# One straight program for the matrix, activation, vector and sync engines of a four-image transformer kernel; GpSimd keeps its loops

### What is the reference?

```python
h = tok(x, conv_w, conv_b, lin_w, lin_b)      # (4, 3136, 128): shifted 1x1 convolution, 2x2 patches
h = concatenate([h, txt], axis=1)             # (4, 3264, 128)
n = layernorm(h)
Q, K, V = n @ Wq + bq, n @ Wk + bk, n @ Wv + bv        # 8 heads of 16
h = h + softmax(Q @ K.T / 4) @ V @ Wo + bo
q = layernorm(h)
sub = scores of 8 heads x 2 halves x 128 experts
s, idx = top_k(sub, 8)                        # for each half; then the best 8 of the 64 pair sums
indices = idx1 * 128 + idx2                   # 8 heads x 8 rows for each token
x = gelu(q . w_down[indices]) * softmax(best_s)
out = h + sum(x * w_up[indices])
```

### What does the change do?

All engines but POOL now go through the supertiles in Python's own loops, so that each supertile is emitted as code of its own with constants for `s`, `b` and all that is worked out from them. The order of work in the supertiles is the same. With constants, two places that asked `isinstance(at, int)` take the branch for constants: it cuts the rows of a piece load, or of a convolution tap, at the edge of the image. POOL's program (`with pool.Fori(...)`) does not go through this function and stays as it is.

```diff
             supertile(2, 0, 2, True, True, True, True, True, START2, 1, 1, JOBS["piece"])
-            with eng.Fori(3, SUP - 1) as s:
+            for s in range(3, SUP - 1):
                 supertile(s, 0, s, True, True, True, True, True, ONE, s, s + 1, JOBS["piece"] * s + JOBS["text"])
             supertile(SUP - 1, 0, SUP - 1, True, True, True, True, True, LAST, NPIECE - 2, NPIECE - 1, IMAGE_JOBS - 2 * JOBS["piece"])
-            with eng.Fori(1, B - 1) as b:
+            for b in range(1, B - 1):
                 supertile(b * SUP, b, 0, True, True, True, True, True, FIRST, 0, b * IMAGE_UNITS, b * IMAGE_JOBS)
-                with eng.Fori(1, SUP - 1) as s:
+                for s in range(1, SUP - 1):
                     supertile(b * SUP + s, b, s, True, True, True, True, True, ONE, s, b * IMAGE_UNITS + s + 1,
                               b * IMAGE_JOBS + JOBS["piece"] * s + JOBS["text"])
...
             done = (B - 1) * IMAGE_JOBS
-            supertile((B - 1) * SUP, B - 1, 0, True, True, True, True, True, NONE, 0, 0, done)
-            with eng.Fori(1, SUP - 1) as s:
+            for s in range(0, SUP - 1):
                 supertile((B - 1) * SUP + s, B - 1, s, True, True, True, True, True, NONE, 0, 0, done)
```

### What does the profiler show before the change?

How to read it: one execution, slowest core, us unless ns; L and a number is a source line. 1 busy time by engine, 2 the same in 40 slices (tenths; PEclk the granted TensorE clock), 3 DMA queues, 4 the chain that set the end, 5 groups by cost and what they waited for, 6 DMA issues and landing times.

```text
span 8826.9 us, 203567 instructions
## 1 busy us (share of the span) xinstructions
PE 7805.9 (88%) x48139; PEld 3331.1 (38%) x48139; DVE 7542.8 (85%) x36233; ACT 5575.8 (63%) x13872; POOL 6428.5 (73%) x6663
## 2 busy tenths in 40 slices
PE   7899999999998998999899999999998888888873
PEld 4343343333433433433333433433433333333331
DVE  5888888888988888988888888888898888888873
ACT  2666666666666666666566666666666666666652
POOL 2377777777777777777777777777777777777777
PEclk8999999999999999999999999999999999999986
DMA  4244444445434444444634444444453333333332
GB/s 101 69 122 117 118 118 117 118 119 140 114 114 117 116 118 117 119 118 118 147 97 117 119 118 117 117 117 117 129 127 96 111 112 111 111 112 112 110 106 81
DMA packets 579130, 1009.87 MB, mean 114 GB/s; under 512 B 240313, under 2 KB 359036, under 8 KB 577660
## 3 DMA queue, kind: packets, MB, share of 16 engines
q0 software_dynamic: 315392, 856.06, 34.1%
q1 hardware_dynamic: 262396, 138.57, 6.3%
HBM read 948.35 MB, written 45.71 MB: 113 GB/s over the span
## 4 chain that ended last, share of the span: by engine, by line
PE 33%; DVE 26%; POOL 20%; issue 17%; ACT 2%; DVEq 1%; DMA 1%; SPq 0%; ACTq 0%; POOLq 0%
POOL gathered L821 20%; PE bank L1606 9%; DVE mxp L1233 8%; PE bank L1731 6%; PE bank L1762 5%; PE bank L1631 5%; DVE gathered L1167 3%; PE bank L1650 3%; PE bank L1689 2%; DVE shared L1349 2%; DVE xd L1167 2%; DVE shared L1344 2%; DVE p L1368 1%; ACT gathered L956 1%; DVE b L1361 1%
## 5 line engine op out<-in xcount | busy, mean ns | idle before, releaser
L821 POOL DMA_INDIRECT gathered<-in_table,idx x6656 | 6384.0, 959 | 2381.8 <-issue 2025.4
L988 ACT ACTIVATE probs<-bank 128x512 f32<-128x512 f32 x5408 | 3173.4, 593 | 2208.8 <-PE bank L1762 2119.1
L1233 DVE TENSOR_REDUCE mxp<-bank 128x1 f32<-128x512 f32 (+1 forms) x5824 | 3474.5, 634 | 643.8 <-PE bank L1631 580.0
L1631 PE MATMUL bank<-key_stack,query_stack 96*128 96x512 bf16 (+1 forms) x5824 | 2049.8, 373 | 567.8 <-DVE mxp L1233 542.1
L956 ACT ACTIVATE gathered<-gathered,gv 128x128 f32<-128x128 f32 x6656 | 2353.7, 392 | 151.8 <-DVE gv L1215 134.8
L1762 PE MATMUL bank<-query_stack,key_stack 128*128 128x256 bf16 x10816 | 2126.0, 281 | 111.5 <-issue 110.1
L1606 PE MATMUL bank<-gathered,idf 128*128 128x512 f32 x3328 | 1952.9, 673 | 191.4 <-ACT gathered L956 175.0
L1167 DVE CUSTOM_DVE_ANT_0 gathered<-x2c,gathered 128x128 f32<-128x128 f32 x6656 | 1806.7, 279 | 247.6 <-DMA gathered<-in_table,idx 245.4
L1731 PE MATMUL bank<-probs,values 128*32 128x256 f32 x21632 | 1930.5, 404 | 3.5 <-issue 3.2
L1762 PEld LDWEIGHTS bank<-query_stack,key_stack 128*128 128x128 bf16 x10816 | 865.7, 102 | 2101.0 <-issue 1723.1
L1631 PEld LDWEIGHTS bank<-key_stack,query_stack 96*128 96x128 bf16 x5824 | 579.3, 100 | 918.9 <-DVE mxp L1233 800.3
(11 more groups left out here) (161 smaller groups left out, 4658.6 us busy)
## 6 DMA issues: line engine op xcount, KB each, us to landing
gathered<-in_table,idx POOLq DMA_INDIRECT x6656
piece_slab<-in_x SPq DMA_DIRECT2D x36, 560.0 KB
query_stack<-q_parts SPq DMA_DIRECT2D x1248, 16.0 KB
key_stack<-key_cols SPq DMA_DIRECT2D x144, 84.0 KB
q_parts<-qparts SPq DMA_DIRECT2D x52, 192.0 KB
key_cols<-piece_parts SPq DMA_DIRECT2D x42, 168.0 KB
hres<-h_rows SPq DMA_DIRECT2D x52, 128.0 KB
out_rows<-ostage SPq DMA_DIRECT2D x104, 64.0 KB
```

What stands on the lines that cost most here:

```text
L821: pool.indirect_dma_start(gat[0:rows, (j % RING) * PAIR + k, :], None, table, bass.IndirectOffsetOnAxis(ap=idx[a][0:rows, col:col + 1], ax ...
L988: act.activation(probs[:, n % 4, :], SCORES[n % 2][:, :], ACT.Exp, scale=E ** -0.5)\
L1233: dve.tensor_reduce(mxp[:, a, c:c + 1], ROWS[turn][:, 0:CW[c]], AX_X, ALU.max).then_inc(r_free, 1)
L1631: pe.matmul(ROWS[turn][:, 0:CW[c]], qst[0:SROWS, head, a * P:(a + 1) * P], kst[0:SROWS, head, c * CH:c * CH + CW[c]], start=True, stop=Tru ...
```

### How fast was the old version?

| | |
|---|---|
| median of 3 runs | 8818.63 us (8810.09 to 8836.96) |
| the profiled execution | 8828.74 us, span 8826.9 us |
| busy: PE, DVE, ACT, POOL | 88%, 85%, 63%, 73% |
| POOL: 6656 gathers | 6384.0 us busy, mean 959 ns, 2381.8 us idle before them |
| chain that ended last | PE 33%, DVE 26%, POOL 20%, issue 17% |
| instructions recorded | 203567 |

### What did the forecast say?

The prediction took POOL's gathers to bound the kernel, with at most 73 us of POOL's waiting for other engines to save. It took 45 us of this: 8818.6 - 45 = 8774 us, range 8735 to 8830.

### Did it help?

New time over old: 0.997, so close to no change.

The straight program took 8794.17 us (median of 8 runs, 8786.85 to 8800.78) against 8818.28 us for the kernel before (8 runs, 8810.09 to 8836.96): ratio 0.997, 95% interval 0.9961 to 0.9979, or 24.1 us less. The two profiled executions are 35.4 us apart (8828.74 and 8793.32 us), since the profiled execution of before lies 10.5 us above its median; what follows compares profiles, and so explains 35 us.

A forecast was written before the change was run, and what follows sets the result against it.

The forecast's parts named there:

- its bound: From first gather to last start, POOL stood still about 68 + 5 = 73 us for other engines; at most this can go.
- POOL sets the pace and not PE with its 88% busy: In the 8481 us from first gather to last start, POOL otherwise runs gather after gather, 1.263 us each.
- the loops cost stops which wait for nothing visible: Register work and loop jumps on PE, ACT, DVE and SP cost stops, up to 4.3 us ahead of a score matmul.
- a straight program meets no new stall in code supply: Instruction queues moved 15.2 MB, so code already streams in with loops; straight code brings fewer instructions, no new stall expected.
- in ordinary supertiles the saving only lengthens the wait for POOL: Away from image boundaries, less register work and fewer jumps only make PE, ACT, DVE and SP wait longer for POOL.
- about 45 of the 73 us of waiting would go: POOL's waits around image boundaries shrink; edge supertiles keep their double pieces, so about 45 us of at most 73 goes.
- the gathers themselves stay as they are: POOL's loops and issue gaps stay over the whole span, with gathers at 1.263 us each; no change in time was counted.
- this sum: Whole kernel: 8818.6 - 45 = 8774 us.
- The way to be slower: Busier other engines or pauseless code streams lengthen each of 6656 gathers by 15 ns: 100 us, about 8874 us; slower 0.09.

### Why was the prediction right in its bound and too high in its gain?

The main cause of the measured outcome: POOL's stream of 6656 gathers, at 162 us a supertile, is the floor of this kernel, and nowhere did the looped engines run far above it. In images 1 and 2 they needed 163.5 to 164 us a supertile, in image 0 as long as POOL, in image 3, where no next image is built, 151 us (read with two of each sixteen gathers left out, so that POOL does not hold them up). The straight program made the other engines much faster, by 300 us in all where two of sixteen gathers were left out (8648.87 us looped, 8348.73 us straight), but with all gathers only what POOL had waited for could be saved, and the time fell by 24 us.

- **That POOL sets the pace and not PE with its 88% busy** was right for the straight program and only partly for the kernel before. With an eighth of the gathers taken from POOL and nothing from PE, the straight kernel fell to 8348.73 us. The looped kernel fell to 8648.87 us, but 160 us of that lie in image 3. Its images 1 and 2, 4261 us in the kernel before, took 4248 us: there the other engines set the pace, 1 to 2 us a supertile above POOL. The forecast came out near all the same, since its bound needed only that POOL wait little, whichever of two nearly level paces is the slower. The sign to look for was that POOL had only 73 us of waiting for others after its first gather, while DVE had 247.1 us of waiting for POOL; after the change this became 28.6 us (18.5 for row numbers, 10.1 for the ring) and 479.0 us.
- **That the loops cost stops which wait for nothing visible** was right. The 39 stops of PE at the jumps back (110.1 us in all) are gone; with two supertiles in an iteration, which leaves 16 jumps, PE stopped 16 times (14 of 16 gathers). By the Trainium skill, page "Runtime: NRT & Kernel Launch", section "Instruction fetch mechanics", a taken branch beyond the code at hand forces a fetch of the target before execution goes on; the stops of 2.5 to 4.0 us that the trace shows at the first matmul after a jump agree with that. They are a cost of every engine at once: with PE alone straight, DVE stopped 98.7 us for nothing visible where it had stopped 11.4, and only 38 of the 300 us came (both with 14 of 16 gathers).
- **That a straight program meets no new stall in code supply** was right: the instruction queues moved 10.6 MB after 15.2, and no new idle time of that kind shows.
- **That in ordinary supertiles the saving only lengthens the wait for POOL** was wrong for images 1 and 2. There the looped engines needed 163.5 to 164 us, more than POOL's 162, and made it wait 11 times, for 1.4 to 2.8 us, in 10 of their supertiles. 23.9 us of waiting stood there, and 0.6 us were left. The prediction had looked at one stretch around an edge, 4000 to 4600 us, where these small waits don't show.
- **That about 45 of the 73 us of waiting would go** was nearly right as a sum, and in part by luck. Behind the first gather POOL's waits fell from 72.8 to 28.6 us, by 44.2. But the prediction placed all of that at the images' edges, where about 26 us went; some 23 us went in ordinary supertiles, and the waits for the ring rose by 5.5.
- **That the gathers themselves stay as they are** is the term that was mis-sized. They took 16.5 us more (6384.0 to 6400.5), against 7.0 us less between them. So 35.4 us were left between the two profiles.
- **That this sum could be taken from the median** was the last miss: the 73 us had been read from an execution 10.5 us above the median of its kernel, so a usual run of before probably had less waiting to give (only this one was profiled). From profile to profile 35.4 us, from median to median 24.1 us; the forecast of 8774 us was 20 us too low.
- **The way to be slower**, gathers lengthened by 15 ns each, was real, at a sixth of its size: they were lengthened by 2.5 ns on average. The prediction named busier engines or code that streams without a pause as the cause; no run separates these, and what the traces show is that nearly all gathers over 1.0 us (650 of 664) run beside one of DVE's dot products of fetched rows. In another form of the program the lengthening took nearly the whole gain: with two supertiles in a loop iteration the waits fell by 36.7 us, the gathers took 30.4 us more, and the kernel took 8818.76 us beside 8819.01 us before.

### What carries over to other kernels?

Look for the engine whose idle time, after its first instruction, is almost all its own "issue"; busy shares don't show it. What it waits for others is the most that speeding up the others can give, and the sum should be taken over the whole span and from an execution near the median. Before the loops of the other engines are unrolled, lighten the pacing engine by a little in one experiment: it shows their own pace (here 163.5 and 156.6 us against 162), and so how much of the gain can be had. Read it stage by stage and not from the total: here the total fell by 168 us with loops, nearly all of it in the one image where the others had time to spare, and in two images of four the engine that was lightened had not set the pace.

### What was not expected of the hardware?

- A jump back of the loops cost the program more than PE's stop shows: 4.5 us for each jump left out, where PE stopped 2.8 us. The granted clock rose with fewer stops: the mean over the span was 0.953 with loops and 0.966 straight, both with 14 of 16 gathers, and PE's busy time fell from 7745.2 to 7602.7 us for the same matmuls. In image 2 the rows (us from and to; sum; busy time of PE, PEld, DVE, ACT, POOL; granted clock; DMA share; GB/s) are, with loops:

```profile
5400.00:6000.00 600.00, 546.82 (x3382) 232.49 (x3381) 526.60 (x2536) 392.67 (x981) 394.41 (x415) 0.95 0.37 105
```

and straight:

```profile
5400.00:6000.00 600.00, 558.06 (x3567) 244.26 (x3567) 549.18 (x2688) 411.22 (x1030) 410.89 (x429) 0.98 0.38 108
```

PE did 5% more matmuls in the same time. The stretch at 0.95 of 2.4 GHz has the stops at the jumps, the one at 0.98 has not; that the stops are what lowers the clock is read from this pair only, in which register work went as well.

- The gathers issued by POOL last longer where DVE computes dot products of fetched rows. In the kernel after, the 2660 gathers with no dot product in their first 0.945 us took 0.947 us on average, the 3996 others 0.971 us. By the Trainium skill, page "SBUF — State Buffer", section "Who interferes with whom", a DVE instruction with two inputs in SBUF contends with a GpSimd instruction that reads SBUF. The trace agrees in that the dot product has both inputs there (`x2c` and `gathered`) and the gather its indices; but most gathers beside a dot product were not longer than 1.0 us (3346 of 3996), and other causes were not excluded.
